# The order of exponential scores and maxima on TensorE within a pair of steps

### What is the reference?

```python
# layer 1: linear attention of 16 heads and a gated FFN; then layer 2, from x and its layernorm xn:
q = (x @ Wqa @ Wqb).reshape(b, s, H, D)               # H = 16 heads of D = 8
kv = (x @ Wkva @ Wkvb).reshape(b, s, KVH, D, 2)       # KVH = 4
...
scores = jnp.einsum('bqhd,bkhd->bhqk', q, k) * scale  # after RoPE
scores = jnp.where(causal[None, None], -jnp.inf, scores)
w = jax.nn.softmax(scores, axis=-1)
out = jnp.einsum('bhqk,bkhd->bqhd', w, v).reshape(b, s, E)
return out @ Wout + bout
# beside it a mixture of 8 experts (each token goes to one): silu(x @ W1[e] + b1[e]) @ W2[e] + b2[e]
```

### What does the change do?

The loop over the two steps of a pair is split in two. Before, TensorE's order was: scores of the first step, maxima of the first step, scores of the second, maxima of the second. After, it is: both scores, then all banks of maxima of both steps. The instructions, their operands and their waits are the same, and so is the order on the other engines.

```diff
             def second_step(t, step):
-                for ahead in range(step, step + 2) if step % 2 == 0 else ():
-                    if batch(t):
-                        exp_scores(t, ahead)
-                    if batch(t + 1):
-                        for n in max_banks(ahead):
-                            max_scores(t + 1, n)
+                both = range(step, step + 2) if step % 2 == 0 else ()
+                for ahead in both if batch(t) else ():
+                    exp_scores(t, ahead)
+                for ahead in both if batch(t + 1) else ():
+                    for n in max_banks(ahead):
+                        max_scores(t + 1, n)
                 for b, u in weighed(t, step):
                     weigh(b, u)
```

### Where does the old version spend its time?

The page is one execution under the profiler, slowest core; times in us unless marked ns, Lnnn a source line. Parts: engine busy times, 40 slices in busy tenths (PEclk is TensorE's granted clock), DMA queues, the critical chain, the costliest instruction groups (busy, mean ns, idle before and its releaser), DMA issues.

```text
span 853.0 us, 16241 instructions
## 1 busy us (share of the span) xinstructions
PE 756.1 (89%) x5562; PEld 384.2 (45%) x5562; DVE 556.9 (65%) x1372; ACT 457.1 (54%) x919; POOL 484.8 (57%) x711
## 2 busy tenths in 40 slices
PE   3689899899999999889789799999999999899985
PEld 1224344444444444434344255555655556555511
DVE  4334646445454545446888688878888888778664
ACT  1456656566666576562034565555465565556682
POOL 4544637365656656573753755758566584354452
PEclk9699999999999999999758799999999999999965
DMA  2996747375766666621913233241432424312051
GB/s 80 125 148 70 91 66 77 68 89 75 90 83 75 87 75 88 75 47 41 235 29 46 92 54 123 91 131 71 117 125 94 126 74 116 131 69 108 25 149 49
DMA packets 73490, 76.83 MB, mean 90 GB/s; under 512 B 10473, under 2 KB 66146, under 8 KB 73408
## 3 DMA queue, kind: packets, MB, share of 16 engines
q1 hardware_dynamic: 68896, 70.75, 43.8%
q0 software_dynamic: 3552, 4.24, 1.9%
q10 hardware_dynamic: 960, 0.79, 0.8%
HBM read 13.37 MB, written 6.92 MB: 24 GB/s over the span
## 4 chain that ended last, share of the span: by engine, by line
PE 37%; DVE 8%; issue 4%; ACT 4%; POOL 3%; SPq 3%; DMA 2%; POOLq 0%; ACTq 0%; DVEq 0%
PE ring_mr_pv L1076 7%; PE av_er L1057 5%; PE ring_mr_pv L1035 4%; DVE ffn_stack L1662 4%; PE misc L1117 3%; PE misc L1125 3%; PE ring_mr_pv L1031 3%; ACT q_stack_probs L1285 2%; SPq L730 2%; PE misc L1003 2%; DMA token_list<-token,pos 1%; PE av_er L838 1%; PE misc L1085 1%; DVE prep_project L1653 1%; POOL q_stack_probs L2007 1%
## 5 line engine op out<-in xcount | busy, mean ns | idle before, releaser
L1174 ACT ACTIVATE squares_experts<-ring_mr_pv 128x512 f32<-128x512 f32 x320 | 183.1, 603 | 141.7 <-PE ring_mr_pv L822 135.6
L1285 ACT ACTIVATE q_stack_probs<-av_er 128x512 f32<-128x512 f32 x320 | 175.2, 596 | 140.0 <-PE av_er L1057 138.2
L1662 DVE TENSOR_REDUCE ffn_stack<-ring_mr_pv 128x1 f32<-128x512 f32 (+3 forms) x352 | 206.3, 633 | 18.3 <-PE ring_mr_pv L1035 15.4
L1866 POOL TENSOR_SCALAR_AFFINE_SELECT squares_experts<-squares_experts 128x640 f32<-128x640 f32 (+2 forms) x192 | 86.9, 482 | 125.5 <-ACT squares_experts L1174 125.3
L2007 POOL TENSOR_SCALAR_AFFINE_SELECT q_stack_probs<-q_stack_probs 128x512 f32<-128x512 f32 x128 | 82.4, 664 | 95.5 <-ACT q_stack_probs L1285 94.9
L822 PE MATMUL ring_mr_pv<-q_stack_probs,k_stack_tiles 96*128 96x512 bf16 (+3 forms) x512 | 112.1, 310 | 4.8 <-DMA q_stack_probs<-parts_rows 4.8
L1031 PE MATMUL ring_mr_pv<-mask,ident_b 64*128 64x128 bf16 (+2 forms) x704 | 109.8, 256 | 7.3 <-DVE ffn_stack L1662 6.8
L838 PE MATMUL av_er<-squares_experts,v_ones_stack 128*32 128x512 f32 (+3 forms) x1024 | 96.1, 448 | 6.8 <-POOL squares_experts L1866 6.8
L822 PEld LDWEIGHTS ring_mr_pv<-q_stack_probs,k_stack_tiles 96*128 96x128 bf16 x512 | 46.2, 103 | 80.0 <-issue 42.7
L879 PE MATMUL misc<-xnT_tanh,ffn_stack 128*128 128x512 f32 x96 | 53.9, 644 | 1.5 <-DVE ffn_stack L1380 0.7
L2049 POOL DMA_INDIRECT expert_out<-sg_tile_out,gate_route x39 | 41.7, 1070 | 23.0 <-DVE sg_tile_out L1717 16.0
(11 more groups left out here) (219 smaller groups left out, 1398.6 us busy)
## 6 DMA issues: line engine op xcount, KB each, us to landing
k_stack_tiles<-squares_experts SPq DMA_DIRECT2D x39, 578.0 KB
q_stack_probs<-parts_rows SPq DMA_DIRECT2D x90, 128.0 KB
k_stack_tiles<-parts_rows SPq DMA_DIRECT2D x90, 128.0 KB
prep_project<-prep_project SPq DMA_DIRECT2D x36, 64.0 KB
ffn_stack<-prep_project SPq DMA_DIRECT2D x36, 64.0 KB
x_all<-L_attn_hidden_states SPq DMA_DIRECT2D x8, 256.0 KB, 8.4
rows<-sg_tile_out SPq DMA_DIRECT2D x8, 256.0 KB, 2.3
squares_experts<-L_ffn_W SPq DMA_DIRECT2D x1, 2048.0 KB
```

The costliest lines, as they stand in the source:

```text
L1174: nc.scalar.activation(squares[:, c % 2, slot], ring[:, n % RING], ACT.Square)\
L1285: nc.scalar.activation(probs[:, u % 2, group_at(n)].rearrange("p h q -> p (h q)"), er[:, n % ER], ACT.Exp, scale=EXP_SCALE).then_inc(exp_d ...
L1662: nc.vector.tensor_reduce(maxima[:, i, h0:h0 + heads], mr[:, (MB * b + n) % MR, 0:heads * keys].rearrange("p (h k) -> p h k", h=heads), AX ...
L1866: g.affine_select(out=view, in_=view, compare_op=ALU.is_ge, fill=0.0, base=0, pattern=pattern, channel_multiplier=-1).then_inc(masked1.sem, 1)
```

### What were the times without the change?

| | before |
|---|---|
| median of 3 runs | 861.82 us (855.51 to 862.21) |
| time of the profiled execution | 854.77 us |
| its span | 853.0 us |
| TensorE (PE) busy, share of the span | 756.1 us, 89% |
| VectorE (DVE) busy | 556.9 us, 65% |
| ScalarE (ACT) busy | 457.1 us, 54% |
| GpSimd (POOL) busy | 484.8 us, 57% |

### What was predicted before the run?

The prediction took TensorE as mostly setting the pace, VectorE close behind. Costs of 5, 3 and 1 us less a 2 us gain made +7 us, perhaps a third hidden: +5 us, 867 us, between 858 and 878 us in 8 of 10 cases.

### Faster or slower?

Run time went up by 0.56%.

| | before | after |
|---|---|---|
| median of 20 runs each | 858.51 us (852.92 to 864.62) | 863.47 us (858.45 to 867.52) |
| time of the profiled execution | 854.77 us | 862.95 us |
| its span | 853.0 us | 861.2 us |

The ratio of after to before is 1.0056, with a 95% interval of 1.0031 to 1.0081: slower by about 4.8 us (2.7 to 7.0 us). The kernel before has a median of 858.51 us over these 20 runs; the first three alone had 861.82 us.

What follows compares the result with a forecast made beforehand.

Steps and rivals of the forecast that it cites:

- TensorE sets the pace, VectorE close behind: Second part of the kernel: TensorE busy 37 to 38 of every 40 us, VectorE 32 to 34, ScalarE only 21 to 23.
- 5 us for second scores that lose their cover: Scores waiting for ScalarE: a third of 68 waits, some 22, lose 0.25 us of cover from maxima; 5 us slower.
- 3 us for two long banks of maxima behind one another: Pairs with the long bank, six short matmuls at worst: maxima must pair with maxima; 16 pairs at 0.2 us, 3 us slower.
- 1 us for VectorE, which gets its first bank later: VectorE gets its first bank of maxima 0.22 us later, having waited for maxima just 22 times, 11.8 us; 1 us slower.
- 2 us gained from earlier second scores: Second scores start 0.34 or 0.67 us earlier; useful where a long bank or VectorE wait stood ahead; 2 us faster.
- A third hidden by VectorE's load: Of the +7 us summed, VectorE's own load hides perhaps a third, leaving +5 us.
- The sum: Whole kernel: +5 + 3 + 1 - 2 = +7 us, perhaps a third hidden, so +5 us, 867 us.
- The rival outcome, 853 us: ScalarE waits mostly from second scores behind maxima awaiting VectorE; a quarter vanishes, 853 us; chance of over 1% faster 0.13.

### Why was the prediction right, and which of its terms were off?

**The cause of the measured outcome.** Slower by 0.56% (0.31 to 0.81%), about 4.8 us; in turns 1 to 6, at the full granted clock in both profiles, 5.50 us longer. The main cause is the wait for ScalarE that no longer has work under it. In pairs of steps that follow one another closely (the close pairs), the second exponential scores can start only some 0.49 us behind the first, with either order, because ScalarE still reads their bank. Before, a bank of maxima ran in that time; now it comes behind. With the new order in these pairs alone (28 of 140) they lost 4.74 us up to the next work in turns 1 to 6, where they lost 4.73 us with the whole change; 3.9 us of it reached the next pair. The kernel with the new order in these pairs alone took 865.14 us, 1.0102 of before (1.0065 to 1.0138), more than with the whole change; its profile has a fall of the granted clock in one place, worth 1.65 us, and the rest of the excess stays open. With the new order everywhere else but in the pairs with the long banks (six matmuls each), the time was 858.0 us, 1.001 of before (0.9983 to 1.0036). With the weighting of the values put between the two scores, so that it fills the wait, 23 such pairs cost 1.16 us instead of 3.9, though that kernel took 877.28 us in all, since VectorE got its maxima 1 us later and TensorE then waited for it. A second, smaller cause are the long banks, 1.9 us of the turns 1 to 6.

**TensorE sets the pace, VectorE close behind.** This step held: 293 of 309 us busy in the six turns, and those turns lengthened by what TensorE lost in single pairs.

**5 us for second scores that lose their cover.** This term was right in kind and size: 22 pairs at 0.25 us were forecast (5.5 us, entered as 5); there are 23 in turns 1 to 6, at 0.21 us in the mean, 4.7 us, of which 3.9 us reached the next pair, and 5 more in turn 0. That a third of the 68 waits for ScalarE are of this kind was assumed and read from no row; that it came so close is in part luck. Three of the pairs, at step 34, lose 0.16 us even with the old order when the other pairs have the new one, as their third bank of maxima then waits longer for VectorE.

**3 us for two long banks of maxima behind one another.** Right in kind, too large: 16 pairs at 0.2 us were forecast; there are 14, 12 of them in turns 1 to 6, at 0.16 us, 1.9 us there. With the new order only in them, each took 1.43 instead of 1.27 us; with the matmuls of both banks issued in turn, 8 of the 12 took 0.98 us. The shorter banks, of three or four matmuls, lose next to nothing: a pair of the shortest took 0.60 us with either order when nothing waited.

**1 us for VectorE, which gets its first bank later.** Right in kind, and a little large. The first bank came 0.23 us later where the scores don't wait (0.22 had been forecast) and 0.50 us where the second scores wait for ScalarE. In turns 1 to 6 VectorE's wait for maxima rose from 10.1 to 21.3 us, nearly all of it without a cost. With the new order only in the 85 pairs there that are neither close nor have long banks, 1.2 us stayed. With the whole change, what can be told from the loss of cover is 0.4 us, where TensorE waits 0.22 us for VectorE in each of two turns; the 0.16 us at step 34 of three turns are in the loss of the close pairs already.

**2 us gained from earlier second scores.** This is the step that failed. No pair became shorter by the earlier scores up to the next work: the 85 pairs that are neither close nor have the long banks came out at +0.13 us in sum. Two later pairs became 0.39 us shorter up to the next scores, but they did so too when they kept the old order. The 0.34 us by which second scores were to start earlier were read in a pair where they waited for ScalarE; they couldn't start early there, and 642.39, the start given for them, stands in no row of the trace. Where they could start early, TensorE's next work didn't wait for the result.

**A third hidden by VectorE's load.** Right in kind, too large. Of 6.8 us lost in single pairs of turns 1 to 6, 5.5 us stayed: 1.3 us, a fifth, was taken up. Waits for VectorE that grew shorter took 1.4 us and a wait for an expert's weights 0.2 us, less the 0.4 us of new waits for VectorE.

**The sum.** The forecast was +5 us to 867 us; measured was +5 us by the medians, to 863.47 us, as the base itself lay at 858.51 us over 20 runs and not at 861.82. That the difference was met to 0.2 us is luck in part: the terms that were too large on the side of the costs and the gain that didn't come made up for one another.

**The rival outcome, 853 us.** It needed second scores that are held up by maxima waiting for VectorE, so that their going first would shorten the wait for ScalarE. The wait for ScalarE didn't shrink: in turns 1 to 6 it was 20.1 us before and 22.7 us after.

### What carries over to other kernels?

When an engine works in order and its next instruction waits, what stands behind it waits too: before two waiting instructions are put in a row, look for what ran between them, and count only the places where the second one really waits (here 28 of 140). Ready work of another kind that stands between two such waits is worth as much as it covers of them (0.21 us in the mean here). Moving it later takes it from the engine that it feeds; a delay of 0.2 to 0.5 us cost nearly nothing here, one of 1 us cost more than the cover gave. When a difference of a few us sits in a kernel with a changing clock, compare the traces pair by pair in a stretch at one clock, not by the span.

### What did the runs show of the hardware?

**Matmuls on the other half of the rows start ahead of earlier ones.** In the kernel before, in a pair with long banks, TensorE's program has the second scores ahead of the second bank of maxima. In its timeline the first matmul of that bank starts first:

```profile
644.74 0.39 PE L1031 MATMUL ring_mr_pv<-mask,ident_b 64*128 64x512 bf16 x1
644.79 0.27 PE L1035 MATMUL ring_mr_pv<-parts_rows,v_ones_stack 48*128 48x128 bf16 x2
```

The scores that stand ahead of it in the program start at 644.90, and the last two matmuls of the first bank, ahead of it too, at 644.79 and behind that. By estimate its half of the rows had been free since about 644.45: the first scores started on it at 644.23, and two masks of the same 512 columns on one half start 0.21 us apart (0.60 us for two in a line, 0.39 for one). So it passed three matmuls and not the whole bank. A look ahead of only a few matmuls would fit what two long banks in a row lose (1.43 us, and 0.98 with their matmuls in turn) and short ones do not; no run tests it by itself. The Trainium skill, in TensorE: Matmul & The Clock Gate, section "Step-by-step: what each phase is for", says that only weight loads are pulled ahead and matmuls stay in program order. This trace differs: a matmul on the other half of the rows starts at 644.74, ahead of three that stand before it, and the measurement decides. The same page of the Trainium skill, in "The mechanism" of its part on packing small matmuls, has matmuls on different row groups start about 4 ns apart. The trace agrees: with the whole change, the two scores of a pair, on different halves, stand in one line at 651.14 that lasts 0.39 us for both, as long as one alone.

**The clock fell behind one wait for a transfer, in some runs.** Behind step 22 of turn 5, TensorE waits for the weights of an expert tile. With the new order only in the close pairs, its next 16 matmuls:

```profile
734.55 2.05 PE L1117 MATMUL misc<-squares_experts,k_stack_tiles 128*128 128x128 f32 x8 [1.83 <-DMA k_stack_tiles<-squares_experts]
736.39 1.72 PE L1125 MATMUL misc<-k_stack_tiles 128*128 128x128 f32 x8
```

and its windows there:

```profile
728.00:734.00 6.00, 4.48 (x37) 1.59 (x37) 3.97 (x9) 3.66 (x8) 3.24 (x4) 1.00 0.33 122
734.00:738.00 4.00, 3.45 (x16) 3.40 (x16) 0.69 (x1) 0.00 (x0) 1.71 (x3) 0.57 0.44 166
738.00:744.00 6.00, 5.49 (x52) 3.15 (x50) 4.95 (x10) 4.09 (x9) 2.04 (x2) 1.00 0.07 23
```

With the whole change, at the same place:

```profile
738.24 1.13 PE L1117 MATMUL misc<-squares_experts,k_stack_tiles 128*128 128x128 f32 x8 [1.75 <-DMA k_stack_tiles<-squares_experts]
739.21 1.06 PE L1125 MATMUL misc<-k_stack_tiles 128*128 128x128 f32 x8
```

The idle times were 1.83 and 1.75 us, yet in one run the granted clock went to its lower level, 1.2 GHz, for the 3.4 us that followed, and in the other it stayed at 2.4 GHz. The kernel before waited 1.93 us there and kept the full clock too, so the length of this wait alone doesn't decide it. The fall is in five of the nine profiles, at this one place, and cost up to 1.65 us with full exponentials. It came with either order of the scores. It may be a part of why the times of one kernel spread over 9 to 12 us; the profiles, one of each kernel, don't show that.
